# One place in the sync engine's order: the second layer's weights and the slot rows of the expert stage

## The chip, the cores and the metric

The kernel runs on one core of one Trainium2 chip. The metric is the device time of one execution in microseconds; of several executions the median is taken.

## The reference

Input is x, 8 images of 256 channels by 64 x 64 positions. First a mixer: a channel norm, a 1x1 convolution to q, k and v, a 5x5 depthwise and a grouped 1x1 convolution beside them, linear attention, a projection with batch norm, and a residual. Then each of the 32768 positions is a token of 256 values, and goes through a mixture of 8 experts, each token through the one with the highest gate (cut):

```python
t = _to_tokens(x)
t = t + _L0_ffn_ref(_ln_t(t), gate_w, gate_b, w1, b1, w2, b2)
...
probs = softmax(x @ gate_w + gate_b); idx = argmax(probs); prb = probs[idx]
pos = rank of the token among its expert's; kept = pos < C          # C = 5120
buf = zeros((E, C, D)).at[idx, pos].set(x, mode='drop')
hmid = relu(einsum('ecd,edf->ecf', buf, w1) + b1)                    # D = 256, F = 1024
ybuf = einsum('ecf,efd->ecd', hmid, w2) + b2
y = ybuf[idx, pos] * (prb * kept)
```

## The kernel before, in words

There are three stages, one after the other. `mixer_and_dispatch` computes the mixer and the gate, writes each token's residual value to `y1` in HBM and scatters its normed row (256 values, gate differences, token number) into `slots`, sorted by expert. `experts` runs the two layers over blocks of slots. `finish` turns `y1` back to channels first and stores the output. The change lies in `experts`.

**Blocks and steps.** There are 72 blocks (NIT = QUADS + NE): 64 of 512 slots, then 8 of 256, here called full and half blocks. A table `keep`, made at run time, tells for each block its expert and its place in `slots`. Each engine runs a program of steps: step m has the first layer of block m, the transposes of block m + 1, the second layer of block m - 1, and the last work on block m - 2. `steps` (L1341) unrolls four steps into one loop body. There is no queue that is shared by the engines: every engine goes through its own list in order, and meets the others at semaphores. `hold` (L80) is a wait and a nop behind it.

**fp32 in two parts.** Each fp32 operand of a matmul is split into a part rounded to the fast format and a rest; three matmuls (high x high, high x low, low x high) make the product. For weights ScalarE makes the high part (`high`, L1518) from the staging tile w1s or w2s, and VectorE the rest (`low`, L1573). There is one staging tile for w1 (1 MB) and one for w2 (1 MB), and two sets of split weights each.

**The engines in step m.** TensorE: `first` (L1474, 48 matmuls into four PSUM banks H in turn), `turn` (L1462, 8 transposes of rows of block m + 1), `second` (L1488, 96 matmuls) of block m - 1. ScalarE: `exp` of the gate differences of block m (L1540), sixteen relus (L1544, L1545) that empty the H banks, the high part of the turned rows (L1514), `scale` and the magnitude of block m - 2 (L1525, L1528), `high` of w1 for block m + 1, `high` of w2 for block m. VectorE: the rest of the hidden values (`hid`, L1611), the rest of the turned rows (L1567), `finite` of block m - 2 (L1577 to L1582, which posts `clean`), `low` of w1, `low` of w2, `chance` (L1586, L1589), and `biased` of block m - 1 (L1597), which adds b2 to the second layer's result and posts `y_out`. GpSimd (POOL): `pick` (L1427), a copy of block m's token numbers that posts `picked`; the add of block m - 2's values to their residuals (L1432); the scatter of the sums to `y1`, four indirect DMAs (L1436), and the wait for their landing; the gather of block m's residuals, four indirect DMAs (L1444). On half blocks these are two each.

**SP in step m**, which is what the change touches (L1397 to L1405), issues all plain loads:

- `load_w1(m + 1)` (L1372) waits for the rest of w1 of block m (`w1_lo`), then issues w1s and b1.
- `load_rows(m + 2)` (L1385) waits for the transposes of block m (`r_full[1]`), for `exp` of block m (`exp_done`) and for `pick` of block m (`picked`), since all three read the tile `rows[par]` that it overwrites; then it issues the rows, 0.5 MB.
- `load_w2(m)` (L1378) waits for the rest of w2 of block m - 1 (`w2_lo`) and for `biased` of block m - 2 (`y_out[1]`), which frees b2; then it issues w2s and b2. Both of these DMAs count on `w2_in`, on which ScalarE's `high` waits.

In the traces SP's waits in `hold` show as line L83, and ScalarE's wait for `w2_in` under the name of the DMA that came last, `b<-in_b`.

Of the kernel before, what the change touches and what calls it, by code (L numbers as in the profile page):

```python
# [79 lines left out]
def hold(eng, sem, value):  # L80

    eng.wait_ge(sem, value)
    eng.nop(nofuse=True)  # L83
# [1204 lines left out]
def experts(nc, keep, D):  # L1288
# [3 lines left out]
    with ExitStack() as ctx:  # L1292
# [48 lines left out]
        def steps(eng, step):  # L1341

            last = QUADS - 2 - (QUADS - 2) % 4
            for n in range(4):
                step(n, n // 2, n % 4)
            with eng.Fori(1, last // 4) as r:
                for four in range(4):
                    step(None, r * 2 + four // 2, four)
            for n in range(last, NIT + 2):
                step(n, n // 2, n % 4)  # L1350

        def is_block(n, off):

            return n is None or 0 <= n + off < NIT

        def tiles(n, off=0):

            return 4 if n is None or n + off < QUADS else 2
# [5 lines left out]
        @block.sync  # L1364
        def _(sp):
            sp.dma_start(ident[:, :], D["con"][:, CON["ident"][0]:CON["ident"][1]]).then_inc(id_in, 16)

            def listed(kind, m, four=True):
                cell = keep[0:1, kind, m:m + 1] if isinstance(m, int) else keep[0:1, kind, bass.ds(m, 1)]
                return sp.value_load(cell, min_val=0, max_val=(NE - 1, NE * NSB if four else 2 * NE * NSB)[kind])  # L1370

            def load_w1(m, par):  # L1372
                hold(sp, w1_lo, m + 1)
                e = bass.ds(listed(0, m), 1)
                sp.dma_start(w1s[:, :, :], D["w1"][e, :, :].rearrange("o (k p) f -> p (o k) f", p=128)).then_inc(w1_in, 16)
                sp.dma_start(b1[par][:, :], D["b1"][e, :, :].rearrange("o p f -> p (o f)")).then_inc(w1_in, 16)

            def load_w2(m, par):  # L1378
                hold(sp, w2_lo, m + 1)
                hold(sp, y_out[1], m + 1)  # L1380
                e = bass.ds(listed(0, m), 1)
                sp.dma_start(w2s[:, :, :], D["w2"][e, :, :].rearrange("o (k p) d -> p (o k) d", p=128)).then_inc(w2_in, 16)
                sp.dma_start(b2[par][:, :], D["b2"][e, :].to_broadcast([128, CH])).then_inc(w2_in, 16)

            def load_rows(m, par, nj):  # L1385
                hold(sp, r_full[1], m + 1)
                hold(sp, exp_done, m + 1)
                hold(sp, picked, m + 1)
                sp.dma_start(rows[par][:, 0:nj, :], D["slots"][bass.ds(listed(1, m, nj == 4) * (128 * nj), 128 * nj), :]
                             .rearrange("(p j) d -> p j d", j=nj))\  # L1390
                    .then_inc(rows_in[par], 16)

            load_w1(0, 0)
            load_rows(0, 0, 4)
            load_rows(1, 1, 4)

            def step(n, q, four):  # L1397
                par = four % 2
                m = 2 * q + par
                if is_block(n, 1):  # L1400
                    load_w1(m + 1, 1 - par)
                if is_block(n, 2):
                    load_rows(m + 2, par, tiles(n, 2))
                if is_block(n, 0):
                    load_w2(m, par)  # L1405

            steps(sp, step)

        @block.gpsimd
# [414 lines left out]
```

## Time and profile before

| | us |
|---|---|
| median of 3 runs | 5913.53 (5910.84 to 5923.66) |
| the profiled execution | 5917.65 |
| its span, first to last instruction | 5915.8 |
| TensorE busy | 5261.3 (89%) |
| TensorE weight loads busy | 4342.3 (73%) |
| VectorE busy | 3513.0 (59%) |
| ScalarE busy | 2828.8 (48%) |
| GpSimd busy | 2391.7 (40%) |
| mean granted TensorE clock | 0.959 |

The mixer takes the first 3980 us or so, the experts run from there to about 5738, and the last 175 us are `finish`. Busy time is summed over the whole program, so it says little of one stage; the section with rows below cuts the expert stage out. A span is from the first to the last instruction of the profiled execution, and its own time lies 1.85 us above it. PE is TensorE, PEld its weight loads, DVE VectorE, ACT ScalarE, POOL GpSimd, SP the sync engine; SPq marks what SP's queue issues.

### The profile page before, as it was taken

The numbers are of one execution on the slowest core, as the hardware profiler recorded it, in microseconds if no ns is written. First come the engines' busy times: TensorE is split into PE (matmuls) and PEld (weight loads), VectorE is DVE, ScalarE is ACT, GpSimd is POOL, SyncE is SP. The second block draws the span as 40 slices with busy tenths as digits, with TensorE's granted clock in tenths as the row PEclk, the third lists the DMA queues.
The fourth block names the chain that finished last, engine by engine and source line by source line (L and its number), as shares of the span: only waits on it lengthen the run. The fifth ranks groups of instructions, "written<-read, shape, count | busy, mean of one in ns | idle before, by whom it ended". The sixth has DMA issues, their size and how long they took to land. (4 is left out here: it accounts for less than half of the span.)

```text
span 5915.8 us, 97422 instructions
## 1 busy us (share of the span) xinstructions
PE 5261.3 (89%) x32604; PEld 4342.3 (73%) x32604; DVE 3513.0 (59%) x5756; ACT 2828.8 (48%) x4652; POOL 2391.7 (40%) x1925
## 2 busy tenths in 40 slices
PE   6988898998998999889899899879999999999865
PEld 3766776776776777667677677758888888888854
DVE  4556556556655756655655565556666666666642
ACT  2334344433433434434444343436666666666642
POOL 2332442433433334143343333323555655555630
PEclk9999999999999999999999999989999999999986
DMA  5863334324424424332432442324444444443349
GB/s 168 246 210 103 123 109 131 117 80 153 145 79 139 142 84 142 106 129 92 137 116 72 154 137 84 129 89 148 152 153 158 151 158 153 156 153 121 113 149 398
DMA packets 515723, 824.99 MB, mean 139 GB/s; under 512 B 52518, under 2 KB 375653, under 8 KB 513249
## 3 DMA queue, kind: packets, MB, share of 16 engines
q1 hardware_dynamic: 459360, 699.58, 35.9%
q0 software_dynamic: 38528, 86.65, 4.4%
q10 hardware_dynamic: 17408, 33.56, 1.5%
q8 instruction: 209, 3.42, 0.2%
q14 instruction: 218, 1.78, 0.1%
HBM read 509.95 MB, written 329.54 MB: 142 GB/s over the span
## 5 line engine op out<-in xcount | busy, mean ns | idle before, releaser
L574 POOL TENSOR_TENSOR toep<-dwt,pwt 128x512 f32<-128x512 f32 x512 | 685.5, 1345 | 978.1 <-PE V L729 944.9
L1474 PE MATMUL H<-rowt,w 128*128 128x512 f32 (+1 forms) x3456 | 818.7, 396 | 93.9 <-ACT hid L1545 70.5
L1474 PEld LDWEIGHTS H<-rowt,w 128*128 128x128 f32 x3456 | 642.9, 197 | 249.2 <-ACT hid L1545 85.9
L1488 PE MATMUL Y<-w,hid 128*128 128x256 f32 x6528 | 786.5, 280 | 1.9 <-DVE val L1597 1.9
L1488 PEld LDWEIGHTS Y<-w,hid 128*128 128x128 f32 x6528 | 773.6, 188 | 2.1 <-DVE w L1573 2.1
L674 PE MATMUL G<-xn,wq 128*128 128x512 f32 x1536 | 690.2, 605 | 31.7 <-DVE grid L1095 14.8
L729 PE MATMUL V<-conv_hi_a,toep_hi_a 128*128 128x256 f32 x2048 | 621.5, 303 | 87.7 <-issue 87.7
L729 PE MATMUL V<-conv_in,toep_hi_a 128*128 128x256 f32 x2048 | 596.1, 291 | 0.0
L674 PEld LDWEIGHTS G<-xn,wq 128*128 128x128 f32 x1536 | 289.5, 193 | 386.0 <-issue 332.1
L729 PEld LDWEIGHTS V<-conv_hi_a,toep_hi_a 128*128 128x128 f32 x2048 | 395.6, 193 | 119.0 <-issue 118.5
L1432 POOL TENSOR_TENSOR res<-res,val 128x1024 f32<-128x1024 f32 (+1 forms) x72 | 291.6, 4050 | 380.3 <-DVE val L1582 378.5
L1611 DVE TENSOR_TENSOR hid<-act_out,hid 128x512 fp32r<-128x512 f32 (+1 forms) x576 | 359.6, 659 | 140.9 <-ACT hid L1545 140.3
L1544 ACT ACTIVATE act_out<-H,b 128x512 f32<-128x512 f32 (+1 forms) x576 | 394.8, 685 | 69.9 <-PE H L1474 45.9
L1444 POOL DMA_INDIRECT res<-y,pick x272 | 314.2, 1155 | 251.3 <-DMA y<-res,pick 183.1
L1436 POOL DMA_INDIRECT y<-res,pick x272 | 357.6, 1315 | 128.7 <-issue 64.5
L729 PEld LDWEIGHTS V<-conv_in,toep_hi_a 128*128 128x128 f32 x2048 | 396.3, 194 | 5.7 <-issue 5.7
L1545 ACT ACTIVATE hid<-H,b 128x512 fp32r<-128x512 f32 (+1 forms) x576 | 396.4, 688 | 0.0
L729 PE MATMUL V<-conv_hi_a,toep_lo 128*128 128x256 f32 x1344 | 389.3, 290 | 0.0
L1573 DVE TENSOR_TENSOR w<-w2s,w 128x2048 fp32r<-128x2048 f32 x72 | 180.4, 2506 | 334.0 <-ACT w L1518 334.0
L729 PE MATMUL V<-conv_hi_b,toep_hi_b 128*128 128x256 f32 x1024 | 304.6, 297 | 78.4 <-DVE toep_lo L1128 46.5
L1518 ACT ACTIVATE w<-w2s 128x2048 fp32r<-128x2048 f32 x72 | 137.9, 1915 | 472.1 <-DMA b<-in_b 472.1
L1095 DVE COPY grid<-G 128x512 f32<-128x512 f32 x192 | 132.1, 691 | 364.4 <-PE G L674 364.4
(221 smaller groups left out, 11414.4 us busy)
## 6 DMA issues: line engine op xcount, KB each, us to landing
spill<-grid SPq DMA_DIRECT2D x192, 578.0 KB, 2.8
conv_in<-spill SPq DMA_DIRECT2D x384, 289.0 KB, 4.2
w1s<-in_w SPq DMA_DIRECT2D x72, 1024.0 KB
w2s<-in_w SPq DMA_DIRECT2D x72, 1024.0 KB, 5.6
xt<-in_x SPq DMA_DIRECT2D x128, 512.0 KB, 3.5
slots<-q SPq DMA_DIRECT2D x81, 536.0 KB, 9.5
rows<-slots SPq DMA_DIRECT2D x64, 536.0 KB, 3.6
q_rows<-qe SPq DMA_DIRECT2D x128, 256.0 KB, 2.6
```

Source lines behind the costliest of these rows:

```text
L574: nc.gpsimd.tensor_tensor(matrices(n // 2)[0][:, n % 2, :, :].rearrange("p q (c s) -> p q c s", c=8), dwt[:, t_ % 2, g, :].rearrange("p (q ...
L674: last = mm(o[:, :], wq[:, k, t_, :], xn[:, k, w * TILE:(w + 1) * TILE], start=k == 0, stop=k == 1)
L729: last = mm(o[:, at:at + 256], w[:, n % 2, q, :], v[:, g, y:y + NB, x:x + NB], start=q + hw + hx == 0, stop=q + hw == 4)
L1432: nc.gpsimd.tensor_tensor(res[par][:, 0:nj, :], res[par][:, 0:nj, :], val[par][:, 0:nj, :], ALU.add)\
L1436: nc.gpsimd.indirect_dma_start(out=D["y1"], out_offset=bass.IndirectOffsetOnAxis(ap=pick[(four + 2) % 4][:, j:j + 1], axis=0), in_=res[par ...
L1444: nc.gpsimd.indirect_dma_start(out=res[par][:, j, :], out_offset=None, in_=D["y1"], in_offset=bass.IndirectOffsetOnAxis(ap=pick[four][:, j ...
L1474: last = mm(Hb[f % 4][:, 0:128 * nj], w1[par][hw][:, k, 128 * f:128 * f + 128], rowt[par][hx][:, k, 0:128 * nj], start=k + hw + hx == 0, s ...
L1488: last = mm(Yb[i][:, at:at + 256], hid[par][hh][:, f, 128 * j:128 * j + 128], w2[par][hw][:, f, :], start=f + hh + hw == 0, stop=f + hh == FT)
L1544: A(act_out[:, f % 4, 0:128 * tiles(n)], Hb[f % 4][:, 0:128 * tiles(n)], ACT.Relu, bias=b1[par][:, f:f + 1])
L1545: A(hid[par][0][:, f, 0:128 * tiles(n)], Hb[f % 4][:, 0:128 * tiles(n)], ACT.Relu, bias=b1[par][:, f:f + 1])\
L1573: V.tensor_tensor(w[1][:, :, :], src[:, :, :], w[0][:, :, :], ALU.subtract).then_inc((w1_lo, w2_lo)[layer], 1)
L1611: V.tensor_tensor(hid[par][1][:, f, 0:wide], act_out[:, f % 4, 0:wide], hid[par][0][:, f, 0:wide], ALU.subtract)\
```

## The change

In each step of SP's program, `load_w2(m, par)` is called ahead of `load_rows(m + 2, ...)` where it was called behind it. The functions themselves, with their waits, are as before.

```diff
                 m = 2 * q + par
                 if is_block(n, 1):
                     load_w1(m + 1, 1 - par)
+                if is_block(n, 0):
+                    load_w2(m, par)
                 if is_block(n, 2):
                     load_rows(m + 2, par, tiles(n, 2))
-                if is_block(n, 0):
-                    load_w2(m, par)
 
             steps(sp, step)
```

## Rows read from the trace of the kernel before

**Rows 1.** Windows: from:to, length, busy of PE PEld DVE ACT POOL, PEclk, DMA, GB/s.

```profile
4037.57:5565.28 1527.71, 1478.36 (x9423) 1322.96 (x9421) 1001.24 (x1236) 1050.39 (x1610) 885.04 (x611) 0.98 0.45 148
5565.28:5699.75 134.47, 97.69 (x750) 95.38 (x748) 84.29 (x141) 86.93 (x174) 69.88 (x49) 0.89 0.41 131
```

**Rows 2.** Timeline, TensorE: start, us, what, [idle before it <- who ended it].

```profile
4333.29 11.37 PE L1474 MATMUL H<-rowt,w 128*128 128x512 f32 x48
...
4356.68 5.76 PE L1474 MATMUL H<-rowt,w 128*128 128x512 f32 x24
4364.92 7.39 PE L1474 MATMUL H<-rowt,w 128*128 128x512 f32 x24 [2.48 <-ACT hid L1545]
```

**Rows 3.** Waits, 4060 to 5560 us: us in total, times, longest.

```profile
ACT w L1518 <- DMA b<-in_b: 427.8, 60, 11.5
```

**Rows 4.** Waits of SP's queue, 3975 to 5740 us.

```profile
SPq L83 <- POOL pick L1427: 814.3, 67, 16.9
...
SPq L83 <- DVE val L1597: 5.3, 3, 3.1
```

**Rows 5.** Timeline of one step, all engines, 4918 to 4951 us.

```profile
4918.81 0.40 SPq L1382 DMA_DIRECT2D w2s<-in_w  x1
...
4923.25 5.77 PE L1474 MATMUL H<-rowt,w 128*128 128x512 f32 x24
...
4927.61 1.91 ACT L1518 ACTIVATE w<-w2s 128x2048 fp32r<-128x2048 f32 x1 [8.73 <-DMA b<-in_b]
...
4930.84 7.41 PE L1474 MATMUL H<-rowt,w 128*128 128x512 f32 x24 [1.83 <-ACT hid L1545]
...
4932.07 1.27 DVE L1597 TENSOR_TENSOR val<-Y,b 128x512 f32<-128x512 f32 x2
...
4941.24 0.20 POOL L1427 CAST pick<-rows 128x4 uint32<-128x4 f32 x1
...
4943.20 1.91 ACT L1518 ACTIVATE w<-w1s 128x2048 fp32r<-128x2048 f32 x1
...
4943.66 0.39 SPq L1382 DMA_DIRECT2D w2s<-in_w  x1
...
4946.93 2.29 DVE L1573 TENSOR_TENSOR w<-w1s,w 128x2048 fp32r<-128x2048 f32 x1
4947.16 4.31 POOL L1432 TENSOR_TENSOR res<-res,val 128x1024 f32<-128x1024 f32 x1 [5.73 <-DVE val L1582]
...
4950.28 9.96 PE L1474 MATMUL H<-rowt,w 128*128 128x512 f32 x42
```

**Rows 6.** Timeline, VectorE: a low part of w2 right behind that of w1.

```profile
4703.53 4.49 DVE L1573 TENSOR_TENSOR w<-w2s,w 128x2048 fp32r<-128x2048 f32 x1
```

**Rows 7.** Groups of POOL, 4060.9 to 5541.9: busy, mean ns | idle before

```profile
L1436 POOL DMA_INDIRECT y<-res,pick x240 | 316.9, 1320 | 112.1 <-issue 58.4 <-POOL res L1432 53.6
L1444 POOL DMA_INDIRECT res<-y,pick x240 | 274.1, 1142 | 207.5 <-DMA y<-res,pick 152.6 <-issue 54.9
L1432 POOL TENSOR_TENSOR res<-res,val 128x1024 f32<-128x1024 f32 x61 | 262.8, 4308 | 350.6 <-DVE val L1582 350.6
L1427 POOL CAST pick<-rows 128x4 uint32<-128x4 f32 x60 | 18.9, 315 | 0.2
```

**Rows 8.** Timeline of two half-block steps: SP loads, gather behind scatters.

```profile
5627.62 0.39 SPq L1382 DMA_DIRECT2D w2s<-in_w  x1
...
5637.06 1.05 POOL L1444 DMA_INDIRECT res<-y,pick  x1 [7.01 <-DMA y<-res,pick]
...
5703.99 0.39 SPq L1382 DMA_DIRECT2D w2s<-in_w  x1
...
5710.91 1.06 POOL L1444 DMA_INDIRECT res<-y,pick  x1 [4.29 <-DMA y<-res,pick]
```

**Rows 9.** Timeline, TensorE, two first layers of half blocks.

```profile
5650.22 5.73 PE L1474 MATMUL H<-rowt,w 128*128 128x256 f32 x48 [1.25 <-DVE w L1573]
...
5664.45 4.23 PE L1474 MATMUL H<-rowt,w 128*128 128x256 f32 x24 [2.41 <-DVE w L1573]
```

## The prediction, made before the change was run

> **What bounds the kernel now.** I read the stages first. [rows 1] cut the expert stage in two: 62 steps of full blocks (m = 2 to 63) in 1527.7 us, 24.64 us each, and seven periods of half blocks in 134.5 us, 19.2 us each. TensorE is busy 1478.4 us of the first stretch, so 49.3 us of it are idle, at a mean granted clock of 0.98; in the half blocks it idles 36.8 of 134.5. What a step costs without a stall is in [rows 2]: the first layer of one block starts at 4333.29, of the next at 4356.68, 23.39 us. In that next step PE does half of its first layer in 5.76 us, sits 2.48 us until ScalarE's `hid`, and needs 7.39 us for the other half, about 1.6 more than the 5.76: after such a stall the granted clock falls to its lower level (1.2 of 2.4 GHz) for a while. In a perfect stage 62 steps are 62 x 23.39 = 1450.2, so **77.5 us** are lost: 49.3 as idle time, 28.2 as slower matmuls behind it.
>
> Then who makes `hid` late. [rows 3]: ScalarE waits 427.8 us in 60 places for the loads of the second layer (the `b` row; b2 follows w2s on the same semaphore), some 7.1 us in each step, before it can round w2. Its relus of the next block stand behind that. Then why the load is late. [rows 4]: SP's longest wait, 814.3 us in 67 places, is for `pick` (L1427), the wait inside `load_rows`; its wait for `val` (L1597), inside `load_w2`, ends last only 3 times, 5.3 us. [rows 5] show a step, first layer at 4923.25. `biased` ends at 4932.07 + 1.27 = 4933.34, from when on all that w2 waits for is there; Pool's `pick` runs at 4941.24; behind it go the rows, and w2 only at 4943.66. ScalarE is through with w1 at 4943.20 + 1.91 = 4945.11 and has to idle. The step before shows the price: w2 issued at 4918.81, ScalarE starts on it at 4927.61, 8.8 us later and 8.73 idle, and PE then stalls 1.83 at 4930.84.
>
> This is a ring, and it explains the average: pick(m), w2(m), ScalarE, first layer and transposes of m+1, scale, `clean`, Pool's add, scatter and gather, pick(m+2). It goes round once in two steps, takes about 49 us, and so holds the step at 24.6 although PE needs 23.39.
>
> **The change, part by part.** It adds and removes no instruction; it moves two DMAs (w2s 1 MB, b2 128 KB) with a register load and two holds past one DMA (rows, 0.5 MB), its register load and its three holds, in SP's program alone. Pool's queue is not touched.
>
> (1) *w2 leaves the ring.* It is free at 4933.34 where it went at 4943.66; with the 0.9 us that SP needs between pick's end (4941.4) and its DMA that is 4934.3, **9.4 us earlier** in this step. In the new steady state DVE's low parts come back to back. Today that is rare, and its price is visible in [rows 6]: the low part of w2 that directly follows that of w1 took 4.49 us, not 2.29, since Pool's add (4.3 us, started at the same place) then overlaps it. I count 10 such among the 62 full steps; none stalls PE. So: low(w1) ends 1.1 us ahead of PE's step (4946.93 + 2.29 = 4949.22 against 4950.28), low(w2) ends at +3.4, chance and `biased` at +5.2, w2 goes at **+6.2**. By the 8.8 us above it has arrived at +15.0. ScalarE wants it when w1 is rounded: 4945.11 is +21.9 in a step that lost 1.83 + 1.6, so +18.5 in an unstalled one. **3.5 us of room.** Cost of the wait: nothing, as long as this room lasts; gain: the whole 7.1 us wait on ScalarE, and with it PE's 77.5.
>
> (2) *Rows leave later?* Rows now stand behind `hold(y_out[1])`. That ends at +5.2, pick at about +18, so rows still go with pick. They are needed by the transposes one step on (+23.4 + 11.2 = +34.6). Zero. Only block 4 goes out later, by a few us, and has a step in hand.
>
> (3) *w1 of the next step* stands behind rows, thus behind pick, before and after. pick at +18 to +19, w1's own wait (low of w1) at +22.3. Zero; the cover is 3 us, and a further step's 16 us before ScalarE needs it.
>
> (4) *What is late next on PE?* low(w1) at 1.1 us before its need. It hangs on PE's own transposes, through ScalarE and DVE, not on a DMA. With ScalarE never behind, this room holds, so I take 23.39 plus 0.06 for the odd jitter (a period of 23.7 occurs now and then): 62 x (24.64 - 23.45) = **74 us**. Bounds: 77.5 and, if (5) binds, far less.
>
> (5) *Scatters meet the load.* Pool's cycle is in [rows 7]: (316.9 + 112.1 + 274.1 + 207.5 + 262.8 + 18.9) / 60 = 19.9 us, of which 152.6 / 61 = 2.5 is the wait for the scatters' landing. The new w2 (+6.2) falls into the scatters, which end at about +8.7 (add at 4947.16, 3.4 less, + 4.3 + 0.9 + 6.25). The trace has that collision in its half blocks, [rows 8]: w2 issued at 5703.99, scatters issued until 5710.91 - 4.29 = 5706.6, landing wait 4.29; and with w2 issued at 5627.62 and w1 1.9 us behind it, scatters until 5637.06 - 7.01 = 5630.05, a wait of 7.01. I take 4.3, since age and number of loads (w1 is 9 us old by then) are those of that row: 21.7 us, still under 23.4. Pool decides from a landing wait of 6.0 us on.
>
> By the Trainium skill (DMA: Bandwidth & Descriptors, "Queues, rings and completion order") a transfer's semaphore lands only after every earlier write of that DMA engine, over all its queues: a rule that speaks against this change. The 4.29 agrees with it, the 7.01 too.
>
> (6) *Half blocks.* Here the two weights (2 MB) have to come every 19.2 us and w2's wait binds at every second step. [rows 9]: 5650.22 to 5664.45 is a step with hardly any w2 wait, 14.2 us, bound by the chain to low(w1) (PE waits 2.41 for it). The ends: 14.2 in all seven gives 35 us, no gain gives 0. Loads come closer together and Pool's landing wait will be nearer 7 than 2, so I take 16: 134.5 - 112 = **22 us**. Start and tail of the stage: 0.
>
> Sum: 74 + 22 = 96, less 2 for what I can't see: 94. The profiled execution took 5917.65 (span 5915.8 and 1.85 around it), which is 4.1 above the median of 5913.53. 5917.65 - 94 = 5823.6 on that execution, **5820** rounded on the median.
>
> **Rivals.**
> *Pool becomes the bound, below today's step.* If the scatters' semaphores wait for all of w2 (8.8 - 2.5 = 6.3 us), the cycle is 19.9 + 3.8 = 23.7: 62 x 0.94 = 58, with a half-block gain of 10, 5846; with 7.0, cycle 24.4, only 15 + 5, 5894. For it: the 7.01 row. Against: there both weights were young. The skill's rule named above would give just this 6.3, if its write is taken as ending with the load.
>
> *Slower.* The same place, dearer: the scatter starts to move only when w2 is through, and its own 2.4 comes on top: landing 8.7, cycle 26.1, 62 x 1.46 = +90, 6004. It decides from a landing wait of 7.3 on, since 24.64 is today's step. Rows go out with pick, so a late Pool holds the transposes after some steps. Against: no row over 7.01.
>
> *Nothing happens.* w2 is held by its own waits as long as by pick, or the earlier load takes so much longer beside scatters and gathers that ScalarE still waits. It would have to take 8.8 + 7.1 = 16 us from w2's issue; 5913. Against: [rows 4], 3 times of 72, and the 10 us in [rows 5].
>
> **How the numbers follow.** Forecast 0.76 (5806 to 5841, for half blocks that give 35 or 0), Pool bound but better 0.14, nothing 0.04, slower 0.06. The likeliest is 5820. The range takes in the forecast and the nearer Pool case: 5804 to 5862, leaving out some 0.17. A measurement here can tell about 0.2% (12 us) from no change: faster 0.90, same 0.04, slower 0.06.
>
> **What would show it.** Right: SP issues w2 before rows in each step, some 9 us earlier; ScalarE's wait for `b` at the rounding of w2 falls from 428 us to almost none; PE's idle before the first layer goes from 49 to a few us and its periods are 23.4; low(w2) lengthens to about 4.4; the landing wait is 3 to 5 us; SP's wait for pick stays. Wrong: landing waits above 6, PE waiting for rows, periods of 23.7 and more; or ScalarE's `b` wait still there, then the load is slower than 8.8; or PE waiting for low(w1) in full steps, then the 1.1 us of room were not enough.

## The result, and the profile after

| | before | after |
|---|---|---|
| median, us | 5913.69 (5910.84 to 5923.66, 4 runs) | 5828.05 (5822.52 to 5833.82, 4 runs) |
| the profiled execution | 5917.65 | 5833.58 |
| its span | 5915.8 | 5831.7 |
| mean granted TensorE clock | 0.959 | 0.962 |

The ratio is 0.9852 (95% interval 0.9837 to 0.9868); on a second chip it was 0.9862 (0.9829 to 0.9895). The change saves 86 us; the forecast was 94, with a range that holds the result. Some executions of any kernel run in a slower state, at a lower granted clock; the medians and ratios in this document leave them out.

The windows of the changed kernel over the same stretches as [rows 1], with the same columns: 62 steps of full blocks, then seven periods of half blocks.

```profile
4046.04:5495.57 1449.53, 1449.53 (x9422) 1310.20 (x9421) 1129.30 (x1237) 1083.26 (x1612) 883.59 (x611) 1.00 0.50 156
5495.57:5617.19 121.62, 98.75 (x750) 96.14 (x749) 93.87 (x140) 84.45 (x171) 65.42 (x48) 0.92 0.47 144
```

TensorE is busy for the whole of the first stretch at full clock: 23.38 us per step, against 24.64. That is 78.2 us of the gain, and 12.9 come from the half blocks (134.5 to 121.6). The two executions split as follows, by the first matmul of the first layer and the first transpose of `finish`: mixer 9.4 us longer (experts' first layer at 4000.24, was 3990.82), experts 90.3 shorter (1666.5 for 1756.8), `finish` 3.2 shorter; in all 84.1, as the spans say. The mixer's code is the same in all kernels of this study, and that point lay anywhere from 3968.7 to 4007.6 us in their fourteen profiles, so I take its 9.4 us for noise. The profiles of one chip bear that out: there it came at 3968.7 and 3981.9 with the new order (r1, e1) and at 3980.7 and 3984.3 with the old one (e6, e2). The expert stage is what to compare.

What ScalarE and POOL wait for in the full blocks now (waits, 4066 to 5490 us, to be read beside [rows 3] and [rows 7]):

```profile
ACT act_out L1544 <- PE H L1474: 301.4, 61, 5.0
POOL res L1444 <- DMA y<-res,pick: 301.3, 61, 5.8
...
POOL res L1432 <- DVE val L1582: 128.2, 55, 54.6
```

ScalarE's 427.8 us for `b` are gone from the list. It waits for TensorE instead, which is what an engine off the path should do. POOL's wait for the landing of its scatters has doubled, from 2.5 to 301.3 / 61 = 4.9 us, and its spare time ahead of the add has fallen from 4.9 to (128.2 - 54.6) / 60 = 1.2 us. SP's queue, whole expert stage, beside [rows 4]:

```profile
SPq L83 <- POOL pick L1427: 810.2, 67, 15.3
...
SPq L83 <- DVE val L1597: 98.8, 64, 4.3
```

SP waits for pick as long as before, but w2 no longer stands behind it, only the rows and, behind them, w1 of the next step. One step of the timeline, all engines (compare [rows 5]):

```profile
4906.57 0.30 POOL L1427 CAST pick<-rows 128x4 uint32<-128x4 f32 x1
...
4907.80 0.34 SPq L1389 DMA_DIRECT2D rows<-slots  x1
...
4908.01 2.28 DVE L1573 TENSOR_TENSOR w<-w1s,w 128x2048 fp32r<-128x2048 f32 x1
4908.24 4.31 POOL L1432 TENSOR_TENSOR res<-res,val 128x1024 f32<-128x1024 f32 x1 [1.37 <-DVE val L1582]
4910.21 4.49 DVE L1573 TENSOR_TENSOR w<-w2s,w 128x2048 fp32r<-128x2048 f32 x1
4911.17 0.39 SPq L1375 DMA_DIRECT2D w1s<-in_w  x1
4911.35 11.36 PE L1474 MATMUL H<-rowt,w 128*128 128x512 f32 x48
...
4915.00 1.29 DVE L1597 TENSOR_TENSOR val<-Y,b 128x512 f32<-128x512 f32 x2
...
4917.08 0.39 SPq L1382 DMA_DIRECT2D w2s<-in_w  x1
...
4924.77 1.04 POOL L1444 DMA_INDIRECT res<-y,pick  x1 [4.69 <-DMA y<-res,pick]
...
4929.46 1.90 ACT L1518 ACTIVATE w<-w2s 128x2048 fp32r<-128x2048 f32 x1
...
4934.73 11.37 PE L1474 MATMUL H<-rowt,w 128*128 128x512 f32 x48
```

w2 goes out 5.7 us into the step and ScalarE takes it at 18.1 with no idle time. low(w1) ends 1.1 us ahead of the step, low(w2) takes 4.49.

The half blocks tell another story. The first three periods (17.6, 18.0 and 16.7 us) still carry work of full blocks, such as the second layer of block 63 and POOL's scatters of blocks 62 and 63; they last 52.3 us together, and 49.7 to 53.2 in every profile of the new order below but those of e1 and e10 (60.5 and 63.3), where w2 is held at pick. The other four take 69.3 us. From the timelines of POOL, SP and TensorE, one of these:

```profile
5570.42 0.19 POOL L1427 CAST pick<-rows 128x2 uint32<-128x2 f32 x1
...
5571.43 0.33 SPq L1389 DMA_DIRECT2D rows<-slots  x1
5572.57 0.38 SPq L1375 DMA_DIRECT2D w1s<-in_w  x1
...
5574.08 0.66 PE L1462 MATMUL R<-ident,rows 128*128 128x128 f32 x4 [1.98 <-DMA rows<-slots]
...
5574.35 0.38 SPq L1382 DMA_DIRECT2D w2s<-in_w  x1
...
5581.63 2.51 POOL L1444 DMA_INDIRECT res<-y,pick  x1 [6.49 <-DMA y<-res,pick]
```

low(w1), which is all that w1's load itself waits for, ended at 5566.3. But w1 stands behind the rows, the rows behind pick, and POOL is late here: all three loads go out together from 5571.4, TensorE waits for the rows, and the scatters (issued until 5575.1) land 6.5 us later, in the midst of 2 MB of weights. That makes the next pick late again. In these periods w1 goes out 6.2 to 7.7 us behind the end of low(w1); in the kernel before it was 0.8 to 3.9. So the change has moved the limit of the half blocks to POOL, as e7 and e8 below bear out.

### The profile page after: what moved, and what is told of

It reads as the page before. It is cut to its first block and busy times, and to the rows that moved or that the text cites. A ratio compares the mean times of both kernels' runs of the same rounds, so it can differ in the third digit from the quotient of the medians.

```text
span 5831.7 us, 97422 instructions
## 1 busy us (share of the span) xinstructions
PE 5237.8 (90%) x32604; PEld 4335.9 (74%) x32604; DVE 3648.9 (63%) x5756; ACT 2859.4 (49%) x4652; POOL 2388.1 (41%) x1925
## 5 line engine op out<-in xcount | busy, mean ns | idle before, releaser
L1474 PE MATMUL H<-rowt,w 128*128 128x512 f32 (+1 forms) x3456 | 781.0, 385 | 19.5 <-DVE w L1573 17.1
L1474 PEld LDWEIGHTS H<-rowt,w 128*128 128x128 f32 x3456 | 622.5, 190 | 157.5 <-DVE w L1573 18.8
L1611 DVE TENSOR_TENSOR hid<-act_out,hid 128x512 fp32r<-128x512 f32 (+1 forms) x576 | 379.1, 680 | 231.2 <-ACT hid L1545 231.2
L1545 ACT ACTIVATE hid<-H,b 128x512 fp32r<-128x512 f32 (+1 forms) x576 | 379.5, 659 | 0.0
L574 POOL TENSOR_TENSOR q<-dwt,pwt 128x512 f32<-128x512 f32 x176 | 231.6, 1319 | 261.4 <-PE V L729 261.0
L563 POOL TENSOR_TENSOR dwt<-xt 128x512 f32<-128x512 f32 x64 | 81.9, 1281 | 622.3 <-DMA xt<-in_x 616.4
```

The source lines that it names most:

```text
L574: nc.gpsimd.tensor_tensor(matrices(n // 2)[0][:, n % 2, :, :].rearrange("p q (c s) -> p q c s", c=8), dwt[:, t_ % 2, g, :].rearrange("p (q ...
L1474: last = mm(Hb[f % 4][:, 0:128 * nj], w1[par][hw][:, k, 128 * f:128 * f + 128], rowt[par][hx][:, k, 0:128 * nj], start=k + hw + hx == 0, s ...
L1545: A(hid[par][0][:, f, 0:128 * tiles(n)], Hb[f % 4][:, 0:128 * tiles(n)], ACT.Relu, bias=b1[par][:, f:f + 1])\
L1611: V.tensor_tensor(hid[par][1][:, f, 0:wide], act_out[:, f % 4, 0:wide], hid[par][0][:, f, 0:wide], ALU.subtract)\
```

## The experiments

Times are medians; each is compared with the kernel before on its own chip. That kernel took 5892.2 us on the chip of r1, e1, e2 and e6, 5902.8 on that of e3, e4, e5 and e7, 5913.2 on that of e8 and e9, and 5911.7 when e10 and e11 ran, while the expectations reckon from 5913; so the ratios are what to hold them against. "Full" is the mean of the 62 full steps in the profile, "half" the seven half-block periods. Two theories stood at the start. *Ring*: pick(m), w2(m), ScalarE, TensorE, `clean`, POOL, pick(m + 2) takes 49 us where two steps of TensorE take 46.8, and the change takes w2 out of it. *Queue*: what counts is that w2's transfer no longer stands behind 0.5 MB of rows.

**r1_change_again**, the changed kernel once more.

> The changed kernel once more, beside the others on the same chip: 5822 to 5834 as before, expert stage some 90 us shorter than in the kernel before. If the 9 us by which the mixer stage was longer in its first profile belong to the change, they are there again; if they are noise of the runs, the start of the experts moves by several us either way.

5808.8, ratio 0.9862. Full 23.38, half 114.4 (first time 121.6). The first layer began at 3968.7 this time, 22 us earlier than in the profile before: the mixer's 9 us are within its noise, and the half blocks too vary by 7 us.

**e1_pick_held**, the new order, but w2 held at pick.

```diff
             def load_w2(m, par):
                 hold(sp, w2_lo, m + 1)
                 hold(sp, y_out[1], m + 1)
+                hold(sp, picked, m + 3)
```

> The new order, but load_w2 also waits for pick, so w2 leaves the queue ahead of the rows and no earlier than pick. Ring theory (the wait for pick is what costs): the ring stays and is only shorter by the rows' place ahead of w2, 1.3 us of issue and perhaps 1 us of transfer in two steps, so 40 to 75 us of the 86 at most: 5840 to 5875, ScalarE still waits several us per step for w2 in the full blocks, PE still stalls. Rival (the place in the queue behind 0.5 MB of rows costs, the wait does not): the whole gain stays, 5828, ScalarE's wait for w2 gone.

Ratio 0.9886 (0.9853 to 0.9918), 5827.8. The windows:

```profile
4028.70:5478.20 1449.50, 1449.50 (x9422) 1309.33 (x9421) 992.21 (x1236) 1068.52 (x1611) 889.65 (x611) 1.00 0.47 156
5478.20:5609.60 131.40, 98.86 (x750) 96.83 (x748) 85.26 (x140) 85.07 (x172) 70.55 (x51) 0.88 0.40 129
```

and its waits, 4049 to 5473 us:

```profile
ACT w L1519 <- DMA b<-in_b: 328.0, 60, 7.1
```

Neither theory had this right. The full blocks keep the whole gain although w2 never goes before pick, and ScalarE still waits 5.5 us per step for it; but TensorE never stalls. The half blocks keep 3 us of it. The time alone would have misled: 5892.2 - 5827.8 is a gain of 64 us, inside the 40 to 75 of the ring theory, where r1 gains 83 on the same chip; but what is missing is missing in the half blocks (131.4 against 114.4), not in stalls of the full ones. Taking the ring apart explains it. I averaged its four pieces over blocks 4 to 61, from the timeline's starts and ends. They add up to two steps whatever the bound is, so the sum alone proves no ring; the pieces show where it got shorter.

| us | pick's end to w2's issue | w2 to ScalarE | ScalarE to POOL's add | add to pick's end | sum |
|---|---|---|---|---|---|
| before | 2.22 | 7.75 | 19.65 | 19.81 | 49.4 |
| e1 | 0.88 | 6.23 | 19.96 | 19.69 | 46.8 |
| e10 (below) | 0.88 | 6.79 | 19.21 | 22.35 | 49.2 |

Going ahead of the rows saves 1.3 us of issue and 1.5 of landing. 49.4 - 2.9 = 46.5 is less than two steps of TensorE (46.8), so by some 0.3 us the ring no longer binds, and waits for TensorE in its third piece. So for the full blocks the place ahead of the rows was enough by itself, but barely; e10 tests this.

**e10_pick_held_pool**, e1 with four memsets (2.6 us) on POOL between add and scatter.

```diff
                     hold(pool, added, m - 1)
+                    for i in range(4):
+                        nc.gpsimd.memset(spare[:, :, :], 0.0).then_inc(spared, 1)
+                        hold(pool, spared, (m - 2) * 4 + i + 1)
```

> The kernel of e1 (new order, w2 also waits for pick) with 2.6 us of memsets on POOL between add and scatter. Ring theory: in e1 the ring is still there and only 3 us shorter, some 46.2 us against two PE steps of 46.8; with 2.6 us it is 48.8 and PE stalls again, with about 1 us per ring of lower clock behind the stall: 24.4 to 24.9 us per full step, 62 to 95 us more than e1. If in e1 the ring is gone, as in the changed kernel, where memsets of 1.3 and 3.9 us left the full step at 23.38: 23.38 again.

Full 24.58 us, stalls are back, 5940.3, ratio 1.0042 (1.0021 to 1.0062), slower than the kernel before:

```profile
4053.40:5577.20 1523.80, 1470.24 (x9422) 1314.71 (x9420) 990.13 (x1236) 1045.41 (x1610) 1016.47 (x855) 0.99 0.45 148
```

As the ring theory had it: 46.5 + 2.6 = 49.1 us for two steps, measured 49.2. In e1 the ring is just short enough; it is not gone.

**e2_before_pool2**, the same four memsets (measured (111.5 + 25.2) / 53 = 2.6 us) in the kernel before.

> The kernel before with some 2.3 us of memsets on POOL between add and scatter. Ring theory: POOL is passed once in two steps, so a full step grows by 1.15 us to 25.8, 62 times, 71 us, with the half blocks 5980 to 6000. Rival (POOL idles 4.9 us per step, so it has room): nothing, 5913. A POOL that every step waits for would give twice as much, 6056.

6037.7, ratio 1.0242 (1.0201 to 1.0284):

```profile
4031.10:5669.90 1638.80, 1517.97 (x9422) 1352.94 (x9422) 1010.94 (x1236) 1064.54 (x1610) 1001.96 (x855) 0.95 0.42 137
```

26.43 per step, 1.79 more than before and above the 1.15 expected. Half of 2.6 is 1.29; the rest is the clock. Steps of 23.4 us and of about 30 now alternate: nearly every long one has a stall of 3.0 to 5.6 us in its first layer, and behind it 24 matmuls that take 7.2 to 8.7 us in place of 5.8. Those slow matmuls lie in the ring themselves, in its third piece, which is 20.61 us here against 19.65. Idle time went from 49.3 to 120.8 us, and what is over (1638.8 - 1450 - 120.8 = 68 us, was 28) is the lower clock. Two steps grew by 3.6 us and not by 5.2, twice the memsets, so POOL is passed once in two steps. The total can't tell this: it is 145 us above the kernel before, about what a POOL in every step would have cost (143), where the full and half steps of the profile show 113; the other 32 are outside them, and their cause isn't shown.

**e3_after_pool1** and **e4_after_pool3**, two (1.3 us) and six (3.9 us) such memsets in the changed kernel.

> The changed kernel with about 1.1 us of memsets on POOL between add and scatter. POOL idles 1.36 us per full step in front of its add, so if that is its room: full blocks stay at 23.39 us, and only the half blocks, where POOL never idles, grow by 7 x 1.1 = 8 us: 5836. If POOL were already the bound: 62 x 1.1 = 68 us more, 5896.

> The same with about 3.4 us. Room of 1.4 us: full blocks go to 23.4 + 2.0 = 25.4 us (less if the landing wait shrinks as the scatters move away from w2), 62 x 2.0 = 124 plus half blocks 24: 5940 to 5980, slower than before the change. If POOL is off the path altogether: 5828.

e3 5836.2 (ratio 0.9883, 0.9857 to 0.9908), e4 5840.6 (0.989, 0.9861 to 0.9919). Full 23.38 in both, half 119.6 and 122.0. For e4 I had expected 5940 to 5980, as the memsets were more than POOL's idle time; that was wrong. Waits of e4, 4062 to 5486 us:

```profile
POOL res L1449 <- DMA y<-res,pick: 155.0, 58, 3.9
```

The landing wait fell from 4.9 to 2.7 us: as POOL runs later, its scatters move away from w2. POOL's add fell from 4.3 to 3.3 us in the mean, since in over half of the steps it no longer overlaps a low part of VectorE and takes 2.4. So POOL's room is the 1.2 us that it idles and another 2.2 and 1.0 that it gets back by being later, 4.4 for 3.9 of memsets. Here six memsets cost nothing per full step, where four cost 1.2 us in e10 and 1.8 in e2: w2 is out of the ring.

**e5_w2_eighth**: from block 1 on only 128 KB of w2 are loaded; the second layer multiplies by mostly stale weights.

```diff
-                sp.dma_start(w2s[:, :, :], D["w2"][e, :, :]...
+                nk = FT if isinstance(m, int) and m == 0 else 1
+                sp.dma_start(w2s[:, 0:nk, :], D["w2"][e, 0:128 * nk, :]...
```

> The changed kernel, but from block 1 on only an eighth of w2 (128 KB) is loaded, so the second layer uses stale weights. Collision theory (the scatters' landing wait of 5.0 us is the w2 transfer in flight): the wait goes back to about 2.4 us in full blocks, POOL's idle time ahead of its add rises from 1.4 to about 4 us, full blocks stay at 23.39, half blocks go from 17.4 to 14.2-15 us: 5805 to 5815. If the landing wait is POOL's own (its DMAs closer together): 5 us and 5828.

5813.9 (ratio 0.9845, 0.9818 to 0.9871). Waits, 4056 to 5480 us:

```profile
POOL res L1433 <- DVE val L1583: 289.4, 61, 54.0
...
POOL res L1445 <- DMA y<-res,pick: 157.6, 61, 3.6
```

The landing wait is 2.6 us again and POOL idles (289.4 - 54.0) / 60 = 3.9 us. So the 4.9 were the w2 transfer in flight. The packets of the changed kernel show how, in the step printed above, whose last two scatters are issued at 4917.23 and 4918.65. First 4918 to 4922 us, then 4922 to 4924.5 (queue, kind: packets, MB, share of the engines' time; q1 carries SP's loads, q0 what POOL issues):

```profile
q1 hardware_dynamic: 1036, 1.05, 84.9%
q0 software_dynamic: 9, 0.00, 0.1%
...
q0 software_dynamic: 96, 0.26, 26.6%
```

While w2 moves the scatters all but stand still, and half of their 0.5 MB follows when it is through. Averaged over blocks 4 to 61, w2 and b2 move for 4.6 us and 57 of 452 KB of scatters with them; the last packet of a scatter ends 9.9 us after the first scatter's issue, here in e5 7.6, and POOL's wait ends 1.5 and 1.4 us behind that packet. Why the scatters stand back is not shown. By the Trainium skill (DMA: Bandwidth & Descriptors, "Queues, rings and completion order") a semaphore lands only after all earlier writes of its DMA engine. These runs don't contradict it, but it isn't what the extra 2.3 us are: the scatters' own packets are late, and the wait ends as soon behind them with the whole w2 as with an eighth. Half 110.7: seven eighths of w2 are worth 4 to 11 us there.

**e6_before_pick_early** and **e7_after_pick_early**: POOL copies the token numbers of block m + 1 ahead of block m - 2's landing wait and block m's gathers, in the kernel before and in the changed one (cut; `take` holds the two lines that go, for the block it is given).

```diff
-                if is_block(n, 0):
-                    hold(pool, rows_in[par], q * 16 + 16)
-                    nc.gpsimd.tensor_copy(pick[four]..., rows[par]...).then_inc(picked, 1)
...
                             ...then_inc(res_out[par], 16)
+                if is_block(n, 1):
+                    take((four + 1) % 4, q + par, 1 - par, tiles(n, 1))
+                if is_block(n, -2):
                     hold(pool, res_out[par], moved(q))
```

> SP in the order of before, rows ahead of w2; on POOL the pick of block m+1 is taken ahead of the landing wait and the gathers of block m, some 8 us earlier. Ring theory: the ring of 49 us loses 2.5 + 5.5 us and falls to 41, under the two PE steps of 46.8, so the full blocks run at 23.4 us as with the change: 5825 to 5840. Rival (order of the transfers decides): nothing, 5913.

> The changed kernel with the early pick of e6. Full blocks: nothing, 23.39 us. Half blocks: rows, w1 and w2 no longer go out together behind a late pick, w1 some 8 us earlier; PE's wait for rows (2 us per step) goes, POOL's own cycle of 17 us stays as it is if it is the bound (5828), and falls to 15-16 if the bunching of the loads made its landing wait of 6.5 us (5810 to 5820).

e6: 5807.6, ratio 0.985 (0.9819 to 0.9882), full 23.38, half 115.1, and SP still has the rows ahead of w2 in each step. Its full blocks, and one pair of loads:

```profile
4027.19:5476.72 1449.53, 1449.53 (x9423) 1309.46 (x9421) 1119.86 (x1237) 1090.52 (x1612) 871.98 (x611) 1.00 0.47 156
...
4902.72 0.34 SPq L1389 DMA_DIRECT2D rows<-slots  x1
4903.93 0.39 SPq L1382 DMA_DIRECT2D w2s<-in_w  x1
```

The queue theory falls as the only cause: shortening POOL's part of the ring does for the full blocks what the change does. e7: 5812.1, ratio 0.984 (0.9819 to 0.986), full 23.38, half 106.2, the last four periods 13.4, 13.3, 13.3 and 14.2. SP and TensorE there:

```profile
5563.67 0.38 SPq L1375 DMA_DIRECT2D w1s<-in_w  x1
...
5566.83 0.38 SPq L1382 DMA_DIRECT2D w2s<-in_w  x1
...
5570.47 0.33 SPq L1389 DMA_DIRECT2D rows<-slots  x1
...
5562.94 5.92 PE L1480 MATMUL H<-rowt,w 128*128 128x256 f32 x48 [1.56 <-DVE w L1579]
...
5576.27 5.74 PE L1480 MATMUL H<-rowt,w 128*128 128x256 f32 x48 [1.32 <-DVE w L1579]
```

w1 and w2 leave soon after their own waits, 0.7 and 3.9 us into the period, the landing wait is 4 to 5 us, and TensorE waits only for low(w1). What held the last four half periods at 17.3 was the late pick with the loads bunched behind it; the first three take 51.9 us here too.

**e8_after_res3** and **e9_after_res3_early**: three residual tiles, so that a gather waits for scatters three blocks back; e9 with the early pick too.

> The changed kernel with three residual tiles in place of two, so POOL's wait for the scatters' landing stands one step later (the mask tile becomes bf16 for the room in SBUF; it holds 0, 1 or a tiny number). Theory (in half blocks POOL's cycle of 17 us with its 6.5 us landing wait is the bound): cycle 10.5 us, half blocks at 14.2 us by the chain to w1's low part: 7 x 3.2 = 22 us, 5806. Full blocks stay at 23.39. Rival (half blocks are bound by the weights' transfers): at most a few us.

> Three residual tiles and the early pick together. If both only serve to unhook SP from POOL, no more than e8, 5806; if transfers collide in the half blocks, in between, 5806 to 5820.

e8: 5820.4, ratio 0.9857 (0.9822 to 0.9892), half 108.7, periods of 14.0 to 14.8 at the end. That is 6 to 13 us less than with the change alone and not the 22 expected, as the first three periods take 51.9 us again. SP issues w1 0.8 to 1.1 us behind low(w1) in each of these steps, as in e7. e9: 5810.0, ratio 0.9837 (0.9799 to 0.9874), half 107.9. Both lift the half blocks to the chain of low(w1), by another door than e7, and together they give no more. The total times of these kernels can't be told apart, 8 to 15 us being within the mixer's noise.

**e11_pick_early_again**, the version of e7 with more rounds.

> The kernel of e7 (the change and the early pick) once more, with more rounds: full step 23.38, half blocks 106 us where the changed kernel had 114 to 122, so a ratio to the kernel before of 0.982 to 0.985 against 0.985 to 0.986 for the change alone; apart by more than the intervals only if they come out narrow.

5814.4, ratio 0.9827 (0.9799 to 0.9854), full 23.38, half 106.5. The profiles agree twice that it saves 8 to 15 us of half blocks over the change alone; the interval still overlaps with that of the change, so in the total it is likely better, not shown.

## Why the prediction was right, and where it was not

**The bound.** Right: a ring of 49 us. e2 and e10 make it longer and e6 shorter, and the full step follows until TensorE's 23.38 is reached; the part of the loss that was slow clock (28 us) came back with the idle time.

**(1) w2 leaves the ring.** Forecast w2 at +6.2 and needed at +18.5; 5.7 and 18.1 measured. low(w2) 4.49 in each step as priced (DVE is busy 1129 us for 1001, 2.1 per step). The room for w2 was larger than the 3.5 us reckoned: it has landed, with b2, 6.1 us after its issue and not 8.8, so 6.3 us ahead of ScalarE. The count of 10 such parts in the kernel before was loose: ten were stretched, only two of them to 4.49 and right behind low(w1). What I didn't see is that the place ahead of the rows is worth 2.9 us of ring by itself, enough for the full blocks (e1); the 9.4 us of earlier issue that I took for the cause are needed for the half blocks, and against any further load on POOL (e3, e4 against e10).

**(2) Rows** go with pick (pick at +18.6 in the step above, for my 18 to 19): right for full blocks.

**(3) w1 behind rows at no cost.** Right in the full blocks. **It failed in the half blocks**: the cover of 3 us that I named there is gone, since POOL lags and pick comes some 4 us into the period, behind low(w1). w1 waits 5 to 7 us for a hold that isn't its own.

**(4) 74 us for the full blocks**: 78.2, the jitter that I took off did not appear (full clock, not one idle gap).

**(5) Landing wait** 4.3, measured 4.9. That POOL decides from 6.0 us on was too strict, as e4 showed: a later POOL meets less of the collision, with w2 and with low(w2).

**(6) Half blocks, 22 us at 16 us per period.** This is the term that was off: 12.9 (17.4 per period) in the first profile, 20.1 (16.3) in the second. The end of "14.2 in all seven" was never near: the first three periods, with full blocks' work still in them, took 49.7 us or more in every profile; the last four reach 13.3 to 14.8 each once pick no longer holds w1 (e7, e8), and r1's last three 14.7 to 15.2 without that. On the two profiled executions the forecast of 94 becomes 84.1 like this: half blocks 9.1 less, full blocks 4.2 more, the 2 held back not needed, start and tail of the stage 0.8 less, `finish` 3.2 more, and the mixer 9.4 less, which is noise. So the near hit on the total is in part luck: the errors of the expert stage cancel to 4 us, 90.3 for 94.

**The rivals.** POOL as the bound holds for the half blocks of the changed kernel, not for the full ones. The slower case did not come: its price of a landing wait over 7.3 us was never reached (6.6 at most). But the mechanism that both rivals rest on is there: two fifths of the scatters' bytes (179 of 452 KB) do wait for all of w2. What was wrong is the length of w2: 8.8 us, and 7.7 in the mean, is what w2 and b2 take to land with the rows right ahead of them; in the changed kernel it is 6.1, and their last packet ends 2.9 us after the last scatter is issued, not 6.3. That nothing would happen is ruled out by the first row, as w2 went 5.7 us into the step and ScalarE stopped waiting.

## What to carry to other kernels

Before moving an issue past a wait, write out the ring that the wait closes over all engines, and compare its length with the bound engine's time for as many steps: if it is longer by a little, any piece that gets shorter will do, and the robust choice is the one that takes the load out of the ring. In an in-order issuing queue, put the load with the longest hold last, and then ask what stands behind it in the next step, in each regime of the kernel: the full blocks and the tail had different answers here.

## What was not expected of the hardware

- A stall costs more than its idle time: behind gaps of 3.0 to 5.6 us, 24 matmuls of 5.8 us took 7.2 to 8.7 (granted clock of the stretch 0.95 in e2, 1.00 where there is no gap). As those matmuls were in the ring, 2.6 us of extra work per ring cost 3.6.
- The landing of an indirect scatter depends on how many bytes of loads are in flight beside it: 2.5 us with 1 MB that is 8 to 9 us old, 4.9 with another one issued some 3 us before the last scatter is out, 6.5 with both new; and 2.6 when the second load is cut to 128 KB. While the load's packets move (1.05 MB in 4 us), those of the scatters all but stop.
- The same mixer code took from 3969 to 4008 us up to the experts' first layer in fourteen profiles, so kernels that differ by 10 us in a later stage are better compared by that stage.
